# High-half products first in each matmul group, with the low half waited for in the middle of the group

**Trace summary.** One profiled execution on the slowest core, in us unless ns is written; L12 is line 12 of the kernel. 1 busy time (PEld: TensorE's weight loads), 2 busy tenths in 40 slices (PEclk: granted clock), 3 DMA queues, 4 the chain that ended last, 5 costly groups with the idle time before them and its releaser, 6 DMA issues.

```text
span 2582.3 us, 43589 instructions
## 1 busy us (share of the span) xinstructions
PE 2391.9 (93%) x14936; PEld 2053.0 (80%) x14936; DVE 2003.8 (78%) x5333; ACT 1537.3 (60%) x3347; POOL 493.4 (19%) x255
## 2 busy tenths in 40 slices
PE   4999999999989999999999999999999999999997
PEld 3788787887878877798777887788877888778875
DVE  5588887788877888778876788767887678877777
ACT  3446773467635775448754487445874467834676
POOL 2121012311122111320122210212012220123101
PEclk7999999999999999999999999999999999999999
DMA  5001320013200132002320023100231013200111
GB/s 180 1 1 31 76 66 10 1 38 77 60 9 1 44 77 54 9 1 51 76 47 9 10 49 81 44 1 17 54 78 34 1 26 72 60 25 1 32 45 41
DMA packets 76101, 102.67 MB, mean 40 GB/s; under 512 B 13792, under 2 KB 46560, under 8 KB 75488
## 3 DMA queue, kind: packets, MB, share of 16 engines
q1 hardware_dynamic: 58976, 82.91, 11.6%
q0 software_dynamic: 16896, 16.78, 4.2%
HBM read 57.69 MB, written 8.39 MB: 26 GB/s over the span
## 4 chain that ended last, share of the span: by engine, by line
PE 60%; DVE 25%; issue 5%; ACT 5%; DMA 1%; SPq 1%; POOL 0%; DVEq 0%; POOLq 0%; ACTq 0%
PE group_bank L1322 41%; PE transposed_bank L1328 8%; PE scores_bank L1322 7%; DVE probs L1238 4%; DVE probsT_low L1245 3%; DVE ln_stats L1059 2%; DVE one_over_count L1145 2%; DVE x_nodes L1065 2%; PE group_bank L1433 2%; DVE xT_low L1224 1%; PE group_bank L1403 1%; DVE q_low L1226 1%; ACT probs L1013 1%; PE group_bank L1328 1%; SPq L908 1%
## 5 line engine op out<-in xcount | busy, mean ns | idle before, releaser
L1013 ACT ACTIVATE probs<-probs,negated_row_max 128x512 f32<-128x512 f32 x704 | 509.4, 725 | 215.3 <-DVE negated_row_max L1238 211.3
L1245 DVE TENSOR_TENSOR probsT_low<-transposed_bank,probsT_high 128x512 fp32r<-128x512 f32 x704 | 469.6, 684 | 77.6 <-ACT probsT_high L1021 74.0
L1238 DVE CUSTOM_DVE_ANT_0 probs<-scores_bank,mask_bias 128x512 f32<-128x512 f32 x704 | 469.0, 683 | 68.8 <-PE scores_bank L1322 34.3
L1328 PE MATMUL transposed_bank<-identity,probs 128*128 128x128 f32 x2816 | 405.3, 275 | 30.3 <-DVE probsT_low L1245 20.7
L1021 ACT CAST probsT_high<-transposed_bank 128x512 fp32r<-128x512 f32 x704 | 395.7, 587 | 57.3 <-PE transposed_bank L1328 49.2
L1328 PEld LDWEIGHTS transposed_bank<-identity,probs 128*128 128x128 f32 x2816 | 324.3, 141 | 94.4 <-ACT probs L1013 37.4
L951 POOL TENSOR_TENSOR x_nodes<-x_nodes,rows_replicated 128x1024 f32<-128x1024 f32 x80 | 191.8, 2398 | 853.4 <-PE group_bank L1433 747.4
L1322 PE MATMUL group_bank<-probsT_low,v 128*128 128x256 f32 x1024 | 276.7, 302 | 0.1
L1322 PE MATMUL group_bank<-probsT_high,v 128*128 128x256 f32 x1024 | 258.9, 285 | 0.0
L1322 PE MATMUL group_bank<-v_low,probsT_high 128*128 128x256 f32 x768 | 220.1, 287 | 9.2 <-DVE probsT_low L1245 9.2
L1322 PE MATMUL group_bank<-xT_low,weights_high 128*128 128x512 f32 x512 | 206.3, 403 | 16.6 <-DVE xT_low L1224 16.5
(11 more groups left out here) (179 smaller groups left out, 5383.7 us busy)
## 6 DMA issues: line engine op xcount, KB each, us to landing
x_unsplit<-in_x SPq DMA_DIRECT2D x16, 512.0 KB, 4.1
x_features<-in_xT SPq DMA_DIRECT2D x16, 512.0 KB, 5.2
labels_T<-in_adjT POOLq DMA_DIRECT2D x16, 512.0 KB, 5.8
mask_bias<-in_adj POOLq DMA_DIRECT2D x16, 512.0 KB, 5.8
stack_q<-q_high SPq DMA_DIRECT2D x128, 64.0 KB, 2.0
stack_k<-q_high SPq DMA_DIRECT2D x128, 64.0 KB, 2.0
stack_q<-xT_high SPq DMA_DIRECT2D x128, 64.0 KB, 2.0
stack_k<-xT_high SPq DMA_DIRECT2D x128, 64.0 KB, 2.0
```

Source lines behind the costliest of these rows:

```text
L1013: nc.scalar.activation(ring(k), ring(k), ACT.Exp, bias=nmax[:, shift_col(k)], scale=-1.0, accum_out=rsum[:, slot(u[1]), u[2], it:it + 1]). ...
L1238: nc.vector.tensor_tensor_reduce(out=ring(k), in0=psS[:, n % 2, :], in1=mbias[slot(b)][:, it, :], scale=1.0, scalar=HIGHEST, op0=ALU.add, ...
L1245: nc.vector.tensor_sub(ptl[slot(u[1])][:, :, o], turned(k).rearrange("p (j i) -> p j i", j=NT), f32(pth[slot(u[1])][:, :, o])).then_inc(pt ...
L1328: mm = nc.tensor.transpose(ps[:, n * P:(n + 1) * P], src, ident[:])
```

**Timings so far.**

- time, median of 3 runs: 2579.68 us (2578.35 to 2585.3)
- profiled execution: 2584.09 us, span 2582.3 us
- PE (TensorE matmul) busy: 2391.9 us (93%), 14936 matmuls
- DVE (VectorE) busy: 2003.8 us (78%)
- ACT (ScalarE) busy: 1537.3 us (60%)
- POOL (GpSimd) busy: 493.4 us (19%)
- chain that ended last: PE 60%, DVE 25%, issue 5%, ACT 5%
- mean granted TensorE clock: 0.981 of full speed

**Task.**

```python
# layer 0: neighbours' means by label, one linear layer, then a GRU
weight = mask / (jnp.sum(mask, axis=-1, keepdims=True) + EPS)
agg = jnp.einsum('dbmn,bnh->bmdh', weight, hid).reshape(hid.shape[0], hid.shape[1], D * H)
out = jax.nn.relu(_linear(agg, Wd, bd))
r = jax.nn.sigmoid(_linear(out, Wri, bri) + _linear(hid, Wrh, brh))
z = jax.nn.sigmoid(_linear(out, Wzi, bzi) + _linear(hid, Wzh, bzh))
n = jnp.tanh(_linear(out, Wni, bni) + r * _linear(hid, Wnh, bnh))
out = (1.0 - z) * n + z * hid
...
# layer 1, twice; layers 2 and 3 are attention of the same kind (3: 8 heads)
scores = jnp.einsum('bof,bif->boi', q, kk) / SCALE
scores = jnp.where(mask, -10000000000.0, scores)
attn = jax.nn.softmax(scores, axis=2)
ctx = jnp.einsum('boi,bid->bod', attn, x)
ctx = jnp.einsum('bnd,ed->bne', ctx, Wc[k])
x = layer_norm(x + ctx, ln_g[k], ln_b[k])
```

**Modification.** The terms of a group are reordered: products with only high halves of what was just made stand first, those with its low half last. `run` takes with each term the semaphore to wait for ahead of that matmul, or none. So q, k, hn, r, in, z, wd, agg, the scores of layers 1a, 1b and 2, the heads' ov and the output's y wait for high halves first and for low halves in their middle. The v groups keep their order and wait. A pv group waits for the transposes of its own two tiles, each ahead of its 128 rows, and no longer for all four. VectorE's first pv step gets a wait for the last tile's row sums. In the plan the steps need both halves, and the new function `ahead` shortens the lag by the time that the group can run before it reaches that half; all engines' orders and the filler follow from the plan made anew.

```diff
-        xt = ("DVE", ("xt", BEFORE[layer], b, 1))
+        xt = [(e, ("xt", BEFORE[layer], b, dt)) for e in ("ACT", "DVE") for dt in range(DT)]
         for c in range(2):
             step = ("k", layer, b, 0) if c and layer != "2" else ("q", layer, b, c)
-            add("PE", step, 6 * MM, xt)
+            add("PE", step, 6 * MM, *xt)
...
-            add("PE", ("pv", layer, b, ip), 24 * MM_HALF, ("DVE", ("T", (layer, b, 0), NT - 1)), ("DVE", ("v", layer, b, 1)))
-            add("DVE", ("pv", layer, b, ip), 1.5 if ip else 1.95, ("PE", ("pv", layer, b, ip)), ("Pool", ("affine", BEFORE[layer], b)))
+            add("PE", ("pv", layer, b, ip), 24 * MM_HALF, *((e, ("T", (layer, b, 0), it)) for it in (2 * ip, 2 * ip + 1) for e in ("ACT", "DVE")),
+                 ("DVE", ("v", layer, b, 1)))
+            add("DVE", ("pv", layer, b, ip), 1.5 if ip else 1.95, ("PE", ("pv", layer, b, ip)), ("Pool", ("affine", BEFORE[layer], b)),
+                ("ACT", ("S", (layer, b, 0), NT - 1)))
...
+def ahead(producer, consumer):
+
+    (pe, p), (ce, c) = producer, consumer
+    if ce != "PE" or pe in ("PE", "SP"):
+        return 0.0
+    low, kind, made = pe != "ACT", c[0], p[0]
+    if made == "xt" and kind in ("q", "k"):
+        return ((4 if low else 0) + (p[3] if low else 2 * p[3])) * MM
+    if (made, kind) in (("agg", "wd"), ("more", "wd")):
+        return (4 * MM + 0.6 if low else 2 * MM * p[2]) if c[2] == 0 else 5 * MM
+    if made == "x" and kind == "agg":
+        return 4 * MM if low else 0.0
+    if made == "xT" and kind == "hn":
+        return 4 * MM if low else 0.0
+    if made == "wd" and kind == "r":
+        return (10 if low else 8) * MM
+    if kind == "S" and made in ("q", "k"):
+        return (2 if c[1][0] != "2" else 5 if low else 2) * MM
+    if kind == "pv" and made == "T":
+        return ((8 if low else 0) + 12 * (p[2] % 2)) * MM_HALF
+    if kind == "ov" and made == "T":
+        return 4 * MM_HALF if low else 0.0
+    if made == "hx" and kind == "y" and c[2] == 0:
+        return (4 + p[2] if low else 2 * p[2]) * MM_HALF
+    return 0.0
...
     if (p[0], c[0]) == ("norm", "xt"):
         return -0.55
+    lag -= ahead(producer, consumer)
     return lag + (0.0 if pe == ce else LAG.get((pe, ce), 0.2))
...
                         if ip == 0:
-
+                            dve.wait_ge(p_ready.sem, p_ready.at(("S", (layer, b, 0), NT - 1)))
...
                 def run(ps, terms):
-                    for n, (a, b) in enumerate(terms):
+                    for n, (a, b, ready) in enumerate(terms):
+                        if ready is not None:
+                            pe.wait_ge(*ready)
                         mm = nc.tensor.matmul(ps, a, b, start=(n == 0), stop=(n == len(terms) - 1))
                     return mm
...
-                def features(name, s, c, high, low):
-
+                def features(name, s, c, high, low, made=None):
+
+                    w = [W(name, kt, c * P, (c + 1) * P) for kt in range(DT)]
+                    ready = [(made(hi, kt), made(lo, kt)) if made else (None, None) for kt in range(DT)]
                     t = []
                     for kt in range(DT):
-                        w = W(name, kt, c * P, (c + 1) * P)
-                        t += terms3(w[0], w[1], high[s][:, kt, :], low[s][:, kt, :])
-                    return t
-
-                def neighbours(s, ht):
+                        t += [(w[kt][1], high[s][:, kt, :], ready[kt][0]), (w[kt][0], high[s][:, kt, :], None)]
+                    return t + [(w[kt][0], low[s][:, kt, :], ready[kt][1]) for kt in range(DT)]
+
+                def neighbours(s, ht, low=None):
                     c = slice(ht * P, (ht + 1) * P)
-                    return [(w[s][:, nt, c], mask[s][:, nt, :]) for nt in range(NT) for w in (xl, xh)]
+                    return [(w[s][:, nt, c], mask[s][:, nt, :], low if w is xl and nt == 0 else None)
+                            for w in (xh, xl) for nt in range(NT)]
...
                     elif kind == "agg":
-                        pe.wait_ge(x_lo.sem, x_lo.at(("x", b)))
-                        mm = run(ps, neighbours(s, k[2]))
+                        pe.wait_ge(x_hi.sem, x_hi.at(("x", b)))
+                        mm = run(ps, neighbours(s, k[2], (x_lo.sem, x_lo.at(("x", b)))))
...
                     elif kind == "wd":
                         et = k[2]
-                        if et == 0:
-                            pe.wait_ge(lo.sem, lo.at(("agg", b, DT - 1)))
-                        t = features("wd1", s, et, qh, ql)
-                        for n, (a, c) in enumerate(t[:-1]):
+                        t = features("wd1", s, et, qh, ql, lambda half, kt: (half.sem, half.at(("agg", b, kt))))
+                        for n, (a, c, ready) in enumerate(t[:-1]):
+                            if et == 0 and ready is not None:
+                                pe.wait_ge(*ready)
                             nc.tensor.matmul(ps, a, c, start=(n == 0), stop=False)
...
                     elif kind in ("hn", "r", "in", "z"):
                         et = k[2]
-                        if kind == "hn" and et == 0:
-                            pe.wait_ge(xT_lo.sem, xT_lo.at(("xT", b)))
                         t = []
-                        if kind != "in":
-                            t += features({"hn": "nh", "r": "rh", "z": "zh"}[kind], s, et, xTh, xTl)
+                        if kind == "hn":
+                            t += features("nh", s, et, xTh, xTl, lambda half, kt: (x_hi.sem, x_hi.at(("xT", b))) if half is hi else
+                                          (xT_lo.sem, xT_lo.at(("xT", b))))
+                        elif kind != "in":
+                            t += features({"r": "rh", "z": "zh"}[kind], s, et, xTh, xTl)
                         if kind != "hn":
-                            pe.wait_ge(lo.sem, lo.at(("wd", b, DT - 1)))
-                            t += features({"in": "ni", "r": "ri", "z": "zi"}[kind], s, et, outh, outl)
+                            t += features({"in": "ni", "r": "ri", "z": "zi"}[kind], s, et, outh, outl,
+                                          lambda half, kt: (half.sem, half.at(("wd", b, kt))))
                         mm = run(ps, t)
...
                     elif kind in ("q", "k"):
                         _, layer, b, c = k
-                        pe.wait_ge(lo.sem, lo.at(("xt", BEFORE[layer], b, DT - 1)))
-                        mm = run(ps, features("a2" if layer == "2" else kind + layer, slot(b), c if layer in "23" else 0,
-                                              xTh, xTl))
+                        mm = run(ps, features("a2" if layer == "2" else kind + layer, slot(b), c if layer in "23" else 0, xTh, xTl,
+                                              lambda half, kt: (half.sem, half.at(("xt", BEFORE[layer], b, kt)))))
...
                         elif layer == "2":
-                            if it == 0:
-                                pe.wait_ge(lo.sem, lo.at(("q", "2", b, DT - 1)))
+                            made = [tuple((half.sem, half.at(("q", "2", b, c))) if it == 0 else None for half in (hi, lo)) for c in range(DT)]
                             t = []
                             for c in range(DT):
-                                t += terms3(qh[s][:, c, i_], ql[s][:, c, i_], xTh[s][:, c, :], xTl[s][:, c, :])
+                                t += [(qh[s][:, c, i_], xTh[s][:, c, :], made[c][0]), (qh[s][:, c, i_], xTl[s][:, c, :], None)]
+                            t += [(ql[s][:, c, i_], xTh[s][:, c, :], made[c][1]) for c in range(DT)]
                         else:
-                            if it == 0:
-                                pe.wait_ge(lo.sem, lo.at(("k", layer, b, 0)))
-                            t = terms3(qh[s][:, 0, i_], ql[s][:, 0, i_], qh[s][:, 1, :], ql[s][:, 1, :])
+                            q, key = (tuple((half.sem, half.at(j + (layer, b, 0)) ) if it == 0 else None for half in (hi, lo)) for j in (("q",), ("k",)))
+                            t = [(qh[s][:, 0, i_], qh[s][:, 1, :], key[0]), (ql[s][:, 0, i_], qh[s][:, 1, :], q[1]),
+                                 (qh[s][:, 0, i_], ql[s][:, 1, :], key[1])]
...
                         if ip == 0:
                             pe.wait_ge(lo.sem, lo.at(("v", layer, b, 1)))
-                            pe.wait_ge(pt_lo.sem, pt_lo.at(("T", (layer, b, 0), NT - 1)))
                         for j in range(2):
                             i_ = slice((2 * ip + j) * P, (2 * ip + j + 1) * P)
+                            tile = ("T", (layer, b, 0), 2 * ip + j)
+                            pe.wait_ge(pt_hi.sem, pt_hi.at(tile))
                             t = []
                             for jt in range(NT):
-                                t += terms3(pth[s][:, jt, i_], ptl[s][:, jt, i_], vh[s][:, jt, :], vl[s][:, jt, :])
+                                t += [(pth[s][:, jt, i_], vl[s][:, jt, :], None), (pth[s][:, jt, i_], vh[s][:, jt, :], None)]
```

(63 more changed lines are left out.)

4 lines of the change are left out of this document (2 added, 2 removed).

**After the run.** Faster: a run takes 1.5% less time than it did.

| | before | after |
|---|---|---|
| time, median | 2579.14 us (2578.35 to 2585.3) | 2541.49 us (2539.78 to 2543.2) |
| ratio | | 0.9849, 95% interval 0.9832 to 0.9866 |
| span of the profiled execution | 2582.3 us | 2541.3 us |
| PE busy / span less PE busy | 2391.9 / 190.4 us | 2384.6 / 156.7 us |
| filler matmuls | 644 | 642 |

The changed kernel is 38 us (1.5%) faster. Of the 41 us between the two spans, 34 are TensorE's idle time and 7 its busy time; the mean granted clock is 0.989, 0.981 before. The page of after: busy times, and the shares of the chain that ended last.

A forecast was written before the change was run, and what follows sets the result against it. TensorE, busy 93% of the span partly with filler, was taken to set the pace, though not alone. The sum was 2580 - 30 - 10 + 6 = 2546 us, between 2515 and 2582 us.

The forecast's parts named there:

- 30 us off for low halves: TensorE's touched groups idle about 47 us behind low halves; starting on high halves removes two thirds, 30 us.
- 10 us off for shorter chains and value groups: Whole kernel: 10 us subtracted in the sum, beside the 30 us for waits on low halves.
- 6 us on for more waits and the new order: TensorE's stream and all engines' queues: about a hundred more waits an image and a plan made anew add 6 us.
- the forecast two thirds: Share of the 47 us of low-half waits expected gone: xT_low waits average 0.7 us, about four high matmuls.
- Shorter chain where one image is alone: A dozen places an image, as 1345 to 1356 us, offer 8 us of chain; a quarter counted, 2 us each of 16 images.
- Value groups, "some us of the same kind": Value groups beginning after two tiles instead of four add some us, like the shorter chains.
- The new order, "may win or lose ten microseconds": Queues of all engines are reordered by the plan made anew, which may win or lose ten microseconds.
- The other way, 25 ns for each added wait: TensorE: some 1,700 added waits each delay a matmul 25 ns, order brings nothing: about 2593 us; chance of slower 0.11.

The follow-up runs named there:

- the plan with 0.230 us: Kernel before and whole change, each planned anew with a matmul of 512 columns counted as 0.230 us for 0.232: 2609.57 and 2573.63 us.

**Why the prediction came out right, and which of its steps did not.**

**The main cause.** The change made TensorE idle less: span less busy time fell from 190.4 to 156.7 us, while the filler stayed (644 and 642 matmuls). Two relaxed waits did it, and the shares depend on the order. With the changed matmul stream put into the old order the kernel took 2560.5 us for 2581.2 us (ratio 0.9917, interval 0.9894 to 0.9940). These 21 us are low halves that are made while high products run, and perhaps in part, as no run separates it, value groups that ask for their own tiles only. The rest, 2560.5 to 2541.5 us, came only with an order planned for the earlier readiness, in which 31 of 48 first value groups stand ahead of the fourth tile's transpose. Each part is needed in that order: with all waits taken at the start of each group the kernel took 2629.8 us, 88 us more than the changed kernel; with the first value groups put back behind the fourth transpose, and made to wait for it, it took 2650.0 us, 108 us more, with 71.6 us more of waits for softmax and cast.

Where the order is planned anew, the value groups' own tiles seem to be the larger part. Alone they took as much off as the whole change (2539.9 us). Four versions were run, with low halves waited for at the start or in the middle and value groups waiting for four tiles or for their own two, each under two plans: the own tiles took 35 us off on average, the low halves in the middle 2 us. A plan altered by under 3% moved the time of one version by 16 to 35 us, so how the 38 us of this one order divide between own tiles, low halves and the chance of the order is not settled.

**Direction and sum.** Forecast were 2546 us: 30 us off for low halves, 10 us off for shorter chains and value groups, 6 us on for more waits and the new order. Measured were 2541.5 us. The sum lies 5 us off, but not because each term was right: the terms do not describe what each part is worth, and the 6 us were not worked out from any row. That it came so near is in good part luck.

**Low halves, forecast 30 us: mechanism right in an unchanged order, term too large.** In the old order the waits of touched groups for low halves fell from 48 to 13 us, 35 us and so rather more than the forecast two thirds; 9.2 of the 35 us are the value groups', where the own tiles act too. But 17 us came back as other waits of TensorE, for VectorE's layer norm results (13.1 to 20.1 us), row maxima (5.4 to 13.4 us) and a DMA (2.9 to 5.3 us). The prediction counted a removed wait as removed time. One place shows it: in the old order the first layer's linear group began four matmuls earlier, its wait shrank from 1.99 to 0.90 us, and the next score tile then waited 1.31 us for VectorE and started only 0.1 us sooner after the same low half. An early start is worth what the next releaser allows. In the new order the waits for low halves fell less, from 48 to 22 us, and over the four versions under two plans each the low halves in the middle were worth 2 us on average.

**Shorter chain where one image is alone, 2 us an image, overlapping the 30:** not measured by itself; whatever it gives in the old order is in the 21 us. The place that the prediction read for it, 1345 to 1356 us, does not show it. The low half of xT that starts there at 1347.11 is on the chain because VectorE's own next work follows it; the TensorE group that reads it starts at 1350.39, 2 us after it is done, without a wait:

```profile
1348.40 0.99 DVE ln_std L1094
...
1350.39 0.39 PE L1322 MATMUL group_bank<-xT_low,weights_high 128*128 128x512 f32 x1
```

**Value groups, "some us of the same kind": the step that was mis-sized most.** Alone on the kernel before they took 2539.9 us, ratio 0.9840, as much as all of the change, and 2555.9 us under a slightly altered plan. The prediction counted them like the low halves, by a wait that gets shorter. But of the kernel before only 9.2 us of waits in 14 places stand at value groups, since the plan had put all 48 first groups behind the fourth tile. What the two tiles do besides is to let a block of 24 matmuls, some 3 us, stand where ScalarE's softmax is the last to be ready. Most of that can't be found among the waits of the kernel before, because there the order hides it. It is found by asking which inputs a group really needs.

**The new order, "may win or lose ten microseconds": too small, by a factor of up to three and a half.** With one planned duration changed by under 3%, the kernel before took 2609.6 for 2581.2 us (ratio 1.0114), the change without early value groups 2563.1 for 2598.5 us, the whole change 2573.6 for 2541.5 us. The whole change under the plan with 0.230 us is 36 us faster than the kernel before under that plan, and 38 us with 0.232 us. So the gain stands in both pairs planned alike, but the forecast range of 2515 to 2582 us held in part by luck: the second order's 2573.6 us lies in it, by 8 us.

**The other way, 25 ns for each added wait: did not happen.** By the code the change adds 118 waits an image to TensorE's stream, 1888 in all, rather more than the 1,700 of the prediction; at 25 ns they would be 47 us. The stream with all of them in the old order was 21 us faster, and its matmuls follow each other at 0.23 us across waits that are satisfied (1345.92, 1346.15, 1346.38, 1346.62 in its timeline, with an added wait ahead of the third), as in the kernel before (1361.39, 1361.62, 1361.85). What does cost is a wait that is not satisfied: with the new order kept and all waits taken at the group's start the kernel took 2629.8 us, 88 us more than the changed kernel, with waits of 37.0 us each for xT_low and probsT_low. The Trainium skill, "TensorE: Matmul & The Clock Gate", section "The mechanism", says that matmuls start and end in program order. By that, one matmul without its operand holds up all behind it. The trace agrees as far as it goes: at that place no matmul starts between 1346.62 and 1347.91, where the first product with the low half starts after 0.90 us of waiting.

**What to carry to other kernels.**

When an operand comes in two halves from two engines, put the products that need only the first half ahead and wait for the second in the middle; here, together with the value groups' narrower wait, it removed 35 us of waits and 21 us of time in an unchanged order. Then ask of each group which producers it truly needs, since a wait that is too wide hardly shows (9.2 us here) when the order already avoids it. Where a program plans the order, compare versions under two or three slightly altered plans: here such an alteration moved the same kernel by 16 to 35 us, as much as the whole change.

**What was not expected of the hardware.**

Extra semaphore waits in TensorE's stream that are already satisfied left no mark at the place looked at: the matmuls of 512 columns keep their 0.23 us from start to start across one. And the same computation in another order took from 2581 to 2610 us, with the granted TensorE clock at 0.981 and 0.980, so that the difference is not one of the clock. Between the two profiled executions 12.4 us are idle time (span less busy time is 190.4 and 202.8 us) and 8.0 us busy time (2391.9 and 2399.9 us), with 675 filler matmuls for 644.
